# A gated delta rule on one core: where TensorE's outputs, first inverse products and gate projection stand in a step

## The chip, the cores and the metric

The kernel runs on one core of one Trainium2 chip, as one program that holds all five stages of a small sequence model. The metric is the device time of one execution in microseconds; less is better. Times are medians of several runs, and the profile is one execution more.

## The reference, cut to what matters

The input is 16 sequences of 512 tokens with 128 features. Four blocks with residuals follow each other: linear attention, a routed feed-forward layer, the gated delta rule, and attention with a capacity-bound mixture of experts. The change touches the delta rule alone:

```python
def _L1_attn_ref(x, W_in, W_ba, conv_w, dt_bias, A_log, norm_w, W_o):
    ...
    H, HD = (16, 64)
    ...
    qkvz = x @ W_in
    q, k, v, z = jnp.split(qkvz, 4, axis=-1)
    b, a = jnp.split(x @ W_ba, 2, axis=-1)
    ...
    qkv = jax.nn.silu(qkv).transpose(0, 2, 1)
    ...
    beta = jax.nn.sigmoid(b)
    g = -A * jax.nn.softplus(a + dt_bias)
    q = _l2norm(q) * HD ** (-0.5)
    k = _l2norm(k)
    ...
    def step(S, inp):
        qt, kt, vt, gt, bt = inp
        S = S * jnp.exp(gt)[..., None, None]
        pred = jnp.einsum('bhk,bhkv->bhv', kt, S)
        S = S + jnp.einsum('bhk,bhv->bhkv', kt, (vt - pred) * bt[..., None])
        o = jnp.einsum('bhk,bhkv->bhv', qt, S)
        return (S, o)
    ...
    y = y * jax.lax.rsqrt(jnp.mean(y * y, axis=-1, keepdims=True) + 1e-06)
    y = norm_w * y * jax.nn.silu(z)
    return y.reshape(Bb, Tt, KV) @ W_o
```

Between the projection and the silu stands a causal convolution over four tokens, for q, k and v. The state S is carried over the tokens of a sequence, for each of the 16 heads.

## The kernel before, in words

The kernel computes the delta rule in chunks of 64 tokens. Two sequences share the 128 partitions, so there are 8 pairs of sequences with 8 chunks each: 64 steps, written out one by one in `delta_phase`. Within a chunk the recurrence becomes a triangular system: with A the weighted products of keys with keys, the rows are solved by T, the inverse of (1 + A). T is built in three layers. POOL inverts the blocks of 16 rows (L1399 to L1409); TensorE then joins them to blocks of 32 (`fourths` L1617, `joined` L1626, `joined_back` L1635) and to the whole chunk (L1719 and L1729).

Each engine runs its own `iteration(p, u)` for every step, and what it does there for which chunk is fixed by the flags `now` (this chunk), `then` (the next), `far` (the one after) and `past` (the one before). The order of each engine's work is the order in which the code is written, and engines wait for each other by semaphores alone: `hold` on PE, SP and POOL, `wait_ge` on DVE and ACT. No scheduler moves anything. So in one step, TensorE (PE) in its order

- multiplies the state with the keys (L1601 into `d_pc`), then the next chunk's keys with keys and queries in two halves of heads (`kkq`, L1591). The second half waits for `o_ready`, as it overwrites the outputs that DVE reads;
- turns the query sums (L1655), convolves a block (`conv`, L1581; four of them, e = 0 to 3, stand in each step, each waiting for the filter on DVE that frees its place), and makes the first inverse products (`fourths`), which wait for tiles that SP loads (`ti_loaded`) and for `x_used`;
- projects v (L1607), with the other blocks of the convolution and the joining products among it, then L1719 and L1729 for the second layer, and the gate z (L1735) in two halves of 512 columns;
- sums the squares of the keys (L1650), solves (L1752), turns keys and outputs (L1642, L1771), updates the state (L1781), multiplies it with the queries (L1601 into `d_pa`), projects the outputs of the step before (L1790, the output projection), forms the outputs of this chunk (L1805), and sums the squares of the queries (L1650).

DVE weighs the key products (`weigh`, L1851 into `d_at`, L1853 into `d_qk`), runs the filter of the convolution (L1836, three operations a block), scales the turned keys (L1943 into `d_ktok`), adds the state, adds the output projection to the tokens (L1964, `x_used`) and adds the outputs (L1970, `o_ready`). ACT evacuates TensorE's sums: L1497 copies what L1719 made (`w5_ready`), L1506 what L1729 made (`tt_ready`). SP issues all DMAs in one queue: eight stores of `d_at`, one load for POOL, the stores and loads of the inverse's blocks (L1308 to L1325), and the tokens (L1301, L1330).

In PSUM, `d_pa` has two pairs of banks, A and B, that several products share in turn; `d_pb` holds the inverse's products, the sums and the output projection; `d_pc` holds the state products and the solution. The places of the waits follow from these shares.

In the profile each fp32 product of the program appears as two matmuls, each with a weight load (engine PEld); transposes appear once. "Products" below are the profile's matmuls.

Of the kernel before, what the change touches and what calls it, by code (L numbers as in the profile page):

```python
# [6 lines left out]
ALU = mybir.AluOpType  # L7
# [4 lines left out]
D = 128  # L12
# [713 lines left out]
DH, DHD, DJ = 16, 64, 8  # L726
TAPS = 4
# [286 lines left out]
def delta_phase(nc, x_in, x_out, h_t, gates, running, a_blocks, t_blocks, w_in, conv_t, norm_w, w_o):  # L1014
# [11 lines left out]
    HALVES = range(2)  # L1026
# [4 lines left out]
    with ExitStack() as ctx:  # L1031
# [57 lines left out]
        A, B = 0, 2  # L1089
# [15 lines left out]
        def cols(m):  # L1105
            return slice(512 * m, 512 * m + 512)
# [442 lines left out]
        def _(pe):  # L1549
# [55 lines left out]
            def project_v(u, m, taps):  # L1605
# [3 lines left out]
                if TAPS - 1 in taps:  # L1609
                    last.then_inc(sem("v_sum"), 1)  # L1610

            def fourths(u, m):

                for h in range(HH * m, HH * m + HH):
                    for b, w in BLOCKS:
                        rows = rows_of(b, w)
                        last = pe.matmul(pb[rows, 0, h * SB:(h + 1) * SB], at[rows, u % 2, h, HB * w:HB * w + HB],  # L1617
                                         ti[rows, h, HB:HB + SB], start=True, stop=True)
                return last
# [37 lines left out]
            def iteration(p, u):  # L1657
# [9 lines left out]
                if then:  # L1667
                    hold(sem("conv_done"), min(turns(p, u), CB * 2 * DJ * NQ // CB) if isinstance(p, int) else turns(p, u))
                    if past:
                        hold(sem("yT_ready"), i - 1)  # L1670
                        hold(sem("qs_taken"), carries(p, u - 1))
                    kkq(p, u + 1, 0)
                    if past:
                        hold(sem("o_ready"), i)
                    elif kept(u + 1):
                        hold(sem("kw_ready"), keeps(p, u + 1))
                    kkq(p, u + 1, 1)
# [2 lines left out]
                    turn_sums(1).then_inc(sem("q_sums_turned"), 1)  # L1680
                if cv:
                    conv(p, u, 0)
                if now:
                    hold(sem("ti_loaded"), 16 * 6 * (i + 1))
                    if past:
                        hold(sem("x_used"), i - 1 + X_AHEAD)
                    fourths(u, 0)
                    fourths(u, 1).then_inc(sem("w4_sum"), 1)
                if then:
                    if isinstance(p, int) and not now:  # L1690
                        pe.wait_ge(sem("weights_ready"), 1)
# [29 lines left out]
                    last.then_inc(sem("w5_sum"), 1)  # L1721
                if cv:
                    conv(p, u, 3)
                if now:
                    hold(sem("w5_ready"), i + 1)
                    hold(sem("tt4_ready"), i + 1)
                    for h in range(DH):
                        for b in SEQS:
                            last = pe.matmul(pb[rows_of(b, 0), 1, h * HB:(h + 1) * HB], w5[rows_of(b, 1), h, :],  # L1729
                                             tt[rows_of(b, 1), h, HB:CH], start=True, stop=True)  # L1730
                    last.then_inc(sem("t5_sum"), 1)
                if then:
                    hold(sem("v_taken"), 2 * k + 2)
                    for m in HALVES:
                        last = pe.matmul(pa[:, B + m, :], tokens_at(u + 1, TAPS - 1, swapped=m),  # L1735
                                         wz[:, cols(m)], start=True, stop=True)
                    last.then_inc(sem("z_sum"), 1)
                if far:
                    if now:
                        hold(sem("tt_ready"), i + 1)  # L1740
# [43 lines left out]
                if now and carried(u):  # L1784
                    hold(sem("yT_ready"), i)
                    against_state(u, queries, pa[:, A:A + 2, :], swapped=True).then_inc(sem("qs"), 1)
                if past:
                    hold(sem("yT_ready"), i)
                    for j in range(DJ):
                        last = pe.matmul(pb[:, 0, 0:D], yT[:, j, :], wo[:, j, :], start=(j == 0), stop=(j == DJ - 1))  # L1790
                    last.then_inc(sem("out_ready"), 1)
                if now:
                    if far and kept(u + 2):
                        hold(sem("kw_ready"), keeps(p, u + 2))
# [5 lines left out]
                    for x in range(HH):  # L1800
                        for m in HALVES:
                            h = HH * m + x
                            for b in SEQS:
# [2 lines left out]
                                                 qk[rows_of(b), u % 2, h, :], y[rows_of(b), h * DHD:(h + 1) * DHD],  # L1806
                                                 start=True, stop=True)
                    last.then_inc(sem("o_sum"), 1)
                if far:
                    hold(sem("n4_ready"), n + 1)  # L1810
                    hold(sem("q_squared"), n + 1)
                    sum_squares(1).then_inc(sem("q_summed"), 1)
# [4 lines left out]
        def _(dve):  # L1817
# [40 lines left out]
            def iteration(p, u):  # L1858
# [93 lines left out]
                if now and kept(u):  # L1952
# [4 lines left out]
                           .then_inc(sem("state_ready"), 1)  # L1957
                    else:
                        dve.tensor_copy(flat_state(state), added).then_inc(sem("state_ready"), 1)
                if past:  # L1960
                    dve.wait_ge(sem("out_ready"), i)
                    dve.wait_ge(sem("x_loaded"), 32 * i)
                    dve.wait_ge(sem("stored"), 32 * i)
                    dve.tensor_tensor(xo[:, :], xt[:, :], pb[:, 0, 0:D], ALU.add).then_inc(sem("x_used"), 1)  # L1964
                if now:
                    if carried(u):
                        dve.wait_ge(sem("qs_taken"), carries(p, u))
                    dve.wait_ge(sem("o_sum"), i + 1)
                    if carried(u):
                        last = dve.tensor_tensor(o[:, :], o[:, :], two(pa, B), ALU.add)  # L1970
                    else:
                        last = dve.tensor_copy(o[:, :], two(pa, B))
                    last.then_inc(sem("o_ready"), 1)
                made[part] += links[0]

            steps(dve, iteration)
# [730 lines left out]
```

## Time and profile before

| what | us |
|---|---|
| runs: lowest, median, highest of 3 | 4217.25, 4231.2, 4237.91 |
| the profiled execution, its own time | 4257.8 |
| its span, from the first instruction to the last | 4256.0 |
| busy: PE, DVE, ACT, POOL | 3447.0, 2962.8, 1981.2, 1731.2 |

An engine's busy time is the time in which it executes; an engine can be busy and still not set the pace, as it is an average over five stages. In a timeline a row is a run of equal instructions: its start, how long the run lasted, engine, source line, what it writes and reads, tile, how many, and in brackets how long the engine had been idle and what ended that. "issue" means that the engine waited for nothing that the profile shows. In the list of waits, a row gives who waited for whom, how long in total, how often and the longest.

### The profile page before, as it was taken

How to read it: one execution, taken by the hardware profiler on the slowest of the kernel's cores; microseconds unless marked ns; L12 is line 12 of the kernel's file. 1: busy time of each engine (PE TensorE's matmuls, PEld its weight loads, DVE VectorE, ACT ScalarE, POOL GpSimd, SP SyncE). 2: the span in 40 equal slices, each digit the busy share in tenths (PEclk: the TensorE clock that was granted, in tenths of full speed). 3: DMA queues.
4: the chain of work that ended last, by engine and by line, in shares of the span. 5: the costliest groups of instructions: out<-in, count | busy, mean ns of one | idle time of the engine just before them, and what ended most of it. 6: DMA issues, size and time to landing. Idle time of an engine off the chain costs nothing. (4 is left out here: it accounts for less than half of the span.)

```text
span 4256.0 us, 157279 instructions
## 1 busy us (share of the span) xinstructions
PE 3447.0 (81%) x66853; PEld 2400.4 (56%) x66853; DVE 2962.8 (70%) x5641; ACT 1981.2 (47%) x4087; POOL 1731.2 (41%) x2586
## 2 busy tenths in 40 slices
PE   5888888865379999999999999999999984888760
PEld 3555555534256666666666666666666663655530
DVE  4666676734367877777787778777777753588848
ACT  1322222225255555555555555555555532577740
POOL 1333333321046565566555555655556552000001
PEclk8999999975589999999999999999999986899975
DMA  0222222237222222222222222222222221011115
GB/s 28 49 51 52 52 53 47 57 56 82 75 39 50 56 56 52 55 53 53 54 54 53 55 47 55 53 55 55 55 52 55 51 39 60 20 26 29 29 22 156
DMA packets 718793, 222.34 MB, mean 52 GB/s; under 512 B 560849, under 2 KB 691865, under 8 KB 717721
## 3 DMA queue, kind: packets, MB, share of 16 engines
q1 hardware_dynamic: 718104, 212.29, 25.6%
q8 instruction: 538, 8.81, 0.9%
q14 instruction: 151, 1.23, 0.1%
HBM read 157.78 MB, written 54.29 MB: 50 GB/s over the span
## 5 line engine op out<-in xcount | busy, mean ns | idle before, releaser
L1836 DVE SCALAR_TENSOR_TENSOR d_acc<-d_pa,d_cq,d_acc 128x512 f32<-128x512 f32 x576 | 431.4, 749 | 39.2 <-ACT d_acc L1424 23.4
L1607 PE MATMUL d_pa<-d_wv,d_hs 128*128 128x512 f32 x768 | 419.5, 673 | 6.2 <-issue 4.8
L1401 POOL TENSOR_TENSOR d_prod<-d_ablk,d_tblk 128x15 f32<-128x15 f32 (+7 forms) x960 | 342.3, 357 | 183.5 <-DMA d_ablk<-a_blocks 110.7
L1405 POOL TENSOR_TENSOR d_tblk<-d_tblk,d_prod 128x28 f32<-128x28 f32 (+7 forms) x896 | 348.8, 389 | 70.1
L1391 POOL TENSOR_TENSOR d_f<-d_ms,d_mhalf 128x16 f32<-128x16 f32 x64 | 239.3, 3739 | 332.5 <-DVE d_ms L1890 332.5
L1386 POOL TENSOR_TENSOR d_dd<-d_dd,d_allowed 128x1024 f32<-128x1024 f32 x64 | 151.1, 2361 | 427.0 <-DVE d_dd L1869 427.0
L1581 PE MATMUL d_pa<-d_hq,d_wqk 128*128 128x259 f32 x768 | 228.0, 421 | 92.5 <-DVE d_acc L1836 65.6
L1424 ACT ACTIVATE d_acc<-d_pa,d_cq 128x512 f32<-128x512 f32 x192 | 132.0, 687 | 338.9 <-PE d_pa L1581 337.3
L266 POOL TENSOR_TENSOR a_act<-a_act,a_cws 128x512 f32<-128x512 f32 x128 | 160.6, 1269 | 277.6 <-DMA a_cws<-cw_rows 171.1
L1836 DVE SCALAR_TENSOR_TENSOR d_acc<-d_pc,d_cq,d_acc 128x512 f32<-128x512 f32 x192 | 144.2, 751 | 112.1 <-ACT d_acc L1424 107.5
L1383 POOL TENSOR_TENSOR d_nr<-d_n,d_half_power 128x16 f32<-128x16 f32 x64 | 192.3, 3004 | 71.8 <-DVE d_n L1929 71.4
L1607 PEld LDWEIGHTS d_pa<-d_wv,d_hs 128*128 128x128 f32 x768 | 142.2, 205 | 124.4 <-issue 115.8
L1581 PEld LDWEIGHTS d_pa<-d_hq,d_wqk 128*128 128x128 f32 x768 | 137.0, 198 | 126.2 <-issue 109.0
L300 ACT ACTIVATE a_sil<-a_gp 128x512 f32<-128x512 f32 x144 | 86.0, 598 | 262.4 <-PE a_gp L385 262.2
L387 PE MATMUL a_up<-a_bhT,a_wu 128*128 128x512 f32 x288 | 157.2, 628 | 61.8 <-DVE a_act L579 60.7
L2280 PE MATMUL e_xp<-e_w,e_yT 128*128 128x512 f32 x256 | 154.4, 688 | 47.3 <-ACT e_part L2166 47.3
L1442 ACT ACTIVATE d_kq<-d_acc 128x512 f32<-128x512 f32 x256 | 160.0, 625 | 64.3 <-DVE d_acc L1836 62.9
L2446 DVE TENSOR_REDUCE e_moe<-e_part 128x128 f32<-128x1152 f32 x64 | 136.5, 2133 | 64.2 <-ACT e_part L2166 56.6
L2166 ACT ACTIVATE e_part<-e_xp,e_rt 128x128 f32<-128x128 f32 x512 | 143.7, 358 | 67.2 <-PE e_xp L2280 65.9
L458 PE MATMUL a_gp<-a_wd,a_act 128*128 128x128 f32 x1152 | 164.8, 307 | 9.4 <-POOL a_act L266 5.9
L458 PEld LDWEIGHTS a_gp<-a_wd,a_act 128*128 128x128 f32 x1152 | 160.0, 222 | 17.6 <-issue 16.0
L385 PE MATMUL a_gp<-a_bhT,a_wg 128*128 128x512 f32 x288 | 165.2, 656 | 1.7 <-DVE a_xo L710 0.9
(387 smaller groups left out, 8693.7 us busy)
## 6 DMA issues: line engine op xcount, KB each, us to landing
a_cws<-cw_rows SPq DMA_DIRECT2D x32, 1024.0 KB, 10.1
d_dd<-running SPq DMA_DIRECT2D x128, 256.0 KB, 4.3
t_blocks<-d_tblk SPq DMA_DIRECT2D x128, 128.0 KB, 1.7
d_hs<-h_t SPq DMA_DIRECT2D x384, 32.0 KB, 2.8
a_blocks<-d_at SPq DMA_DIRECT2D x512, 16.0 KB, 1.8
d_ablk<-a_blocks SPq DMA_DIRECT2D x64, 128.0 KB
d_tt<-t_blocks SPq DMA_DIRECT2D x512, 16.0 KB
d_hn<-h_t SPq DMA_DIRECT2D x192, 32.0 KB, 2.0
```

The source lines that it names most:

```text
L266: pool.tensor_tensor(act_sb[:, b, :], act_sb[:, b, :], cws[:, m % 2, b, :], ALU.mult)\
L385: pe.matmul(gp[:, :], wg[:, b, :], bhT[:, m % 2, :], start=True, stop=True).then_inc(sem("gate_sum"), 1)
L387: pe.matmul(up[:, :], wu[:, b, :], bhT[:, m % 2, :], start=True, stop=True).then_inc(sem("up_sum"), 1)
L458: last = pe.matmul(gp[:, c * P:(c + 1) * P], act_sb[:, b, c * P:(c + 1) * P], wd[:, b, :], start=(b == 0), stop=(b == NB))
L1383: pool.tensor_tensor(nr[:, :], n4[:, :], half_power[:, :], ALU.pow).then_inc(sem("nr_ready"), 1)
L1391: pool.tensor_tensor(f[:, :], ms[:, :], mhalf[:, :], ALU.pow).then_inc(sem("f_ready"), 1)
L1401: link(pool.tensor_tensor(prod[:, 0:n, 0:s + 1], ablk[:, s, s + 1:SB].unsqueeze(2).to_broadcast([P, n, s + 1]), tblk[:, 0, s, 0:s + 1].uns ...
L1405: link(pool.tensor_tensor(tblk[:, 0, s + 1:SB, 0:s + 1], tblk[:, 0, s + 1:SB, 0:s + 1], prod[:, 0:n, 0:s + 1], ALU.subtract))
L1442: act.activation(kq[:, n, j, kind, :, :, :].rearrange("p c b t -> p b c t"), acc[:, e % 2, :].rearrange("p (b c t) -> p b c t", b=2, t=CH) ...
L1581: last = pe.matmul(raw(e)[:, b, 0:QH], wqk[:, col * P:(col + 1) * P], hq[:, n, b, :], start=True, stop=True)
L1607: last = pe.matmul(pa[:, B + m, :], tokens_at(u, t), wv[:, t, cols(m)], start=(t == 0), stop=(t == TAPS - 1))
L1836: last = dve.scalar_tensor_tensor(out=own, in0=raw(e)[:, :, t:t + QT], scalar=cq[:, t, col:col + 1], in1=own, op0=ALU.mult, op1=ALU.add)
```

## The change

Three places of TensorE's order are rewritten, and one of DVE's. First, the outputs of a chunk (L1805) stand ahead of the output projection (L1790); on DVE the addition of the outputs accordingly stands ahead of the addition to the tokens. Second, `fourths` moves from behind the first block of the convolution to between the two halves of `kkq`, with its two waits. Third, the gate projection becomes a function for one half of its columns; the first half, with the wait for `v_taken`, stands ahead of the products of L1729 and the second behind them. No instruction is added or taken away, and no wait either.

```diff
+            def project_z(u, m):
+                return pe.matmul(pa[:, B + m, :], tokens_at(u, TAPS - 1, swapped=m),
+                                 wz[:, cols(m)], start=True, stop=True)
...
                     kkq(p, u + 1, 0)
+                if now:
+                    hold(sem("ti_loaded"), 16 * 6 * (i + 1))
+                    if past:
+                        hold(sem("x_used"), i - 1 + X_AHEAD)
+                    fourths(u, 0)
+                    fourths(u, 1).then_inc(sem("w4_sum"), 1)
+                if then:
                     if past:
                         hold(sem("o_ready"), i)
...
                 if cv:
                     conv(p, u, 0)
-                if now:
-                    hold(sem("ti_loaded"), 16 * 6 * (i + 1))
-                    if past:
-                        hold(sem("x_used"), i - 1 + X_AHEAD)
-                    fourths(u, 0)
-                    fourths(u, 1).then_inc(sem("w4_sum"), 1)
...
                 if cv:
                     conv(p, u, 3)
+                if then:
+                    hold(sem("v_taken"), 2 * k + 2)
+                    project_z(u + 1, 0)
                 if now:
                     hold(sem("w5_ready"), i + 1)
...
                 if then:
-                    hold(sem("v_taken"), 2 * k + 2)
-                    for m in HALVES:
-                        last = pe.matmul(pa[:, B + m, :], tokens_at(u + 1, TAPS - 1, swapped=m),
-                                         wz[:, cols(m)], start=True, stop=True)
-                    last.then_inc(sem("z_sum"), 1)
+                    project_z(u + 1, 1).then_inc(sem("z_sum"), 1)
...
-                if past:
-                    hold(sem("yT_ready"), i)
-                    for j in range(DJ):
-                        last = pe.matmul(pb[:, 0, 0:D], yT[:, j, :], wo[:, j, :], start=(j == 0), stop=(j == DJ - 1))
-                    last.then_inc(sem("out_ready"), 1)
                 if now:
                     if far and kept(u + 2):
...
                     last.then_inc(sem("o_sum"), 1)
+                if past:
+                    hold(sem("yT_ready"), i)
+                    for j in range(DJ):
+                        last = pe.matmul(pb[:, 0, 0:D], yT[:, j, :], wo[:, j, :], start=(j == 0), stop=(j == DJ - 1))
+                    last.then_inc(sem("out_ready"), 1)
```

On DVE, the four lines that end in `x_used` (L1960 to L1964) move behind the ones that end in `o_ready` (L1965 to L1973).

TensorE's order at the end of one step and the start of the next, before. L1790 is the output projection, L1805 the outputs, L1591 the key products, L1617 `fourths`:

```order
L1601 MATMUL d_pa<-d_state,d_kq 64x64 x32
L1790 MATMUL d_pb<-d_wo,d_yT 128x128 x8
L1805 MATMUL d_pa<-d_y,d_qk 64x64 x32
L1650 MATMUL d_pb<-d_sqT,d_of_head 32x128 x8
L1601 MATMUL d_pc<-d_state,d_kq 64x64 x32
L1591 MATMUL d_pa<-d_kq 64x128 x32
L1655 MATMUL d_pb<-d_ident,d_sums 128x128
L1581 MATMUL d_pa<-d_hq,d_wqk 128x259 x2
L1617 MATMUL d_pb<-d_ti,d_at 32x16 x64
L1607 MATMUL d_pa<-d_wv,d_hs 128x512 x3
```

The same place with the change. L1804 are now the outputs, L1811 the output projection, L1621 `fourths`:

```order
L1601 MATMUL d_pa<-d_state,d_kq 64x64 x32
L1804 MATMUL d_pa<-d_y,d_qk 64x64 x32
L1811 MATMUL d_pb<-d_wo,d_yT 128x128 x8
L1654 MATMUL d_pb<-d_sqT,d_of_head 32x128 x8
L1601 MATMUL d_pc<-d_state,d_kq 64x64 x32
L1591 MATMUL d_pa<-d_kq 64x128 x16
L1621 MATMUL d_pb<-d_ti,d_at 32x16 x64
L1591 MATMUL d_pa<-d_kq 64x128 x16
L1659 MATMUL d_pb<-d_ident,d_sums 128x128
L1581 MATMUL d_pa<-d_hq,d_wqk 128x259 x2
L1607 MATMUL d_pa<-d_wv,d_hs 128x512 x3
```

The outputs stand next to the products of state and queries, and `fourths` between two halves of 16 key products; the convolution is behind them.

TensorE's order in the middle of a step, before. L1581 is the last block of the convolution, L1729 the second layer's last products, L1735 the gate projection:

```order
L1719 MATMUL d_pb<-d_ti,d_at 32x32 x32
L1581 MATMUL d_pa<-d_hq,d_wqk 128x259 x2
L1729 MATMUL d_pb<-d_tt,d_w 32x32 x32
L1735 MATMUL d_pa<-d_wz,d_hn 128x512 x2
L1650 MATMUL d_pb<-d_sqT,d_of_head 32x128 x8
```

And with the change, where L1613 is the gate projection, L1737 the second layer's last products and L1654 the sums of squares:

```order
L1724 MATMUL d_pb<-d_ti,d_at 32x32 x32
L1581 MATMUL d_pa<-d_hq,d_wqk 128x259 x2
L1613 MATMUL d_pa<-d_wz,d_hn 128x512
L1737 MATMUL d_pb<-d_tt,d_w 32x32 x32
L1613 MATMUL d_pa<-d_wz,d_hn 128x512
L1654 MATMUL d_pb<-d_sqT,d_of_head 32x128 x8
```

One of the two gate products stands ahead of the second layer's last products, and one is left between these and the sums of squares.

## Rows read from the trace of the kernel before

**Rows 1.** The page: its first line, and the instruction queue's packets, MB, share.
```profile
span 4256.0 us, 157279 instructions
...
q8 instruction: 538, 8.81, 0.9%
```
**Rows 2.** Tile d_at: runs, ns shortest/median/longest, first and last start, shape.
```profile
L1851 DVE TENSOR_TENSOR d_at<-d_dd,d_pa x128: 675/686/690, 1201.2 to 3496.1; 128x512 f32<-128x512 f32 x128
```
**Rows 3.** PE's waits from 1200 to 3560 us: total us, times, longest us.
```profile
PE d_pb L1617 <- issue: 45.5, 27, 2.5
PE d_pb L1729 <- ACT d_w L1497: 34.8, 64, 1.5
PE d_pa L1591 <- issue: 22.3, 25, 1.9
...
PE d_pa L1581 <- DVE d_qk L1853: 21.8, 47, 1.0
...
PE d_pb L1617 <- DMA d_ti<-t_blocks: 2.7, 4, 1.4
```
**Rows 4.** PE's timeline in a step that was held up: start us, us, what.
```profile
2430.52 0.43 PE L1591 MATMUL d_pa<-d_kq 64*64 64x128 f32 x3 [0.30 <-issue]
2430.89 0.33 PE L1655 MATMUL d_pb<-d_ident,d_sums 128*128 128x128 f32 x1
2431.11 1.11 PE L1581 MATMUL d_pa<-d_hq,d_wqk 128*128 128x259 f32 x4
2432.15 1.16 PE L1617 MATMUL d_pb<-d_ti,d_at 32*32 32x16 f32 x117
2435.38 0.30 PE L1617 MATMUL d_pb<-d_ti,d_at 32*32 32x16 f32 x11 [2.07 <-issue]
2435.69 4.26 PE L1607 MATMUL d_pa<-d_wv,d_hs 128*128 128x512 f32 x6
```
**Rows 5.** Busy us by engine, granted clock (0.61), DMA share, GB/s of a stretch.
```profile
2436.00:2440.00 4.00, 4.00 (x7) 1.64 (x6) 3.93 (x6) 1.25 (x1) 2.38 (x1) 0.61 0.31 50
```
**Rows 6.** PE's timeline, end of one undisturbed step and the next.
```profile
2459.57 1.16 PE L1781 MATMUL d_pc<-d_y,d_ktok 64*64 64x64 f32 x64
2460.96 1.16 PE L1601 MATMUL d_pa<-d_state,d_kq 64*64 64x64 f32 x64 [0.24 <-ACT d_yT L1530]
2462.06 2.05 PE L1790 MATMUL d_pb<-d_wo,d_yT 128*128 128x128 f32 x16
2464.04 1.16 PE L1805 MATMUL d_pa<-d_y,d_qk 64*64 64x64 f32 x64
...
2465.96 1.16 PE L1601 MATMUL d_pc<-d_state,d_kq 64*64 64x64 f32 x64 [0.18 <-DVE d_state L1956]
2467.09 2.22 PE L1591 MATMUL d_pa<-d_kq 64*64 64x128 f32 x64
...
2469.93 1.11 PE L1581 MATMUL d_pa<-d_hq,d_wqk 128*128 128x259 f32 x4 [0.36 <-DVE d_qk L1853]
2470.97 1.30 PE L1617 MATMUL d_pb<-d_ti,d_at 32*32 32x16 f32 x128
2472.29 2.81 PE L1607 MATMUL d_pa<-d_wv,d_hs 128*128 128x512 f32 x6
...
2485.23 1.14 PE L1581 MATMUL d_pa<-d_hq,d_wqk 128*128 128x259 f32 x4
2486.84 1.20 PE L1729 MATMUL d_pb<-d_tt,d_w 32*32 32x32 f32 x64 [0.46 <-ACT d_w L1497]
2487.97 1.98 PE L1735 MATMUL d_pa<-d_wz,d_hn 128*128 128x512 f32 x4
```
**Rows 7.** ACT's timeline of the same step: the copy of what L1729 made.
```profile
2488.07 1.19 ACT L1506 ACTIVATE d_tt<-d_pb 32x512 f32<-32x512 f32 x2 [0.30 <-PE d_pb L1729]
```
**Rows 8.** DVE's timeline of the same steps: the turned keys, the third filter block.
```profile
2460.86 1.23 DVE L1943 TENSOR_TENSOR d_ktok<-d_pa,d_wr 128x1024 f32<-128x1024 f32 x1 [0.73 <-PE d_pc L1781]
...
2482.32 2.32 DVE L1836 SCALAR_TENSOR_TENSOR d_acc<-d_pa,d_cq,d_acc 128x512 f32<-128x512 f32 x3
```

More of the change, by code:

```diff
@@ L1959, in iteration @@
                         dve.tensor_copy(flat_state(state), added).then_inc(sem("state_ready"), 1)
[L1960 to L1964, printed above, removed]
                 if now:
@@ L1973, in iteration @@
                     last.then_inc(sem("o_ready"), 1)
+                if past:
+                    dve.wait_ge(sem("out_ready"), i)
+                    dve.wait_ge(sem("x_loaded"), 32 * i)
+                    dve.wait_ge(sem("stored"), 32 * i)
+                    dve.tensor_tensor(xo[:, :], xt[:, :], pb[:, 0, 0:D], ALU.add).then_inc(sem("x_used"), 1)
                 made[part] += links[0]
```

## The prediction

> **What bounds the kernel now.** The page was read first: a span of 4256.0 us, and beside the data a queue of instructions, 538 packets with 8.81 MB [rows 1]. Then the times of the row that starts each step of the delta stage: its 128 runs (two a step, 64 steps) start from 1201.2 to 3496.1 us; less the two operations of 0.68 us that lie between a step's first and second, a step takes (3496.1 - 1.3 - 1201.2) / 63 = 36.4 us [rows 2]. All three edits lie in that stage. Then the waits of PE in it [rows 3]: L1729 waits 34.8 us for ACT and L1581 21.8 us for DVE, but L1617 and L1591 sit idle 45.5 + 22.3 = 67.8 us for "issue", that is, for nothing that a semaphore shows. The timelines of a step that was held up [rows 4] and of one that was not [rows 6] tell the two kinds apart. In the undisturbed step PE runs its products one behind another with gaps of 0.18 to 0.46 us: PE sets the pace.
>
> **What the "issue" gaps are.** In [rows 4] PE stops inside a run of equal products, with 3 of 64 key products left and again after 117 of 128 in L1617, where no wait stands in the code. Between the ends of the two gaps lie 3 + 1 + 4 + 117 = 125 products, so 250 instructions with their weight loads, and a few waits. The instruction queue moved 8.81 MB / 538 = 16.4 KB a packet [rows 1]. I read this as PE's program coming in packets of about 125 products, and PE standing still when the next has not come. From the end of one gap to the end of the next are 2435.38 - 2430.52 = 4.86 us: what a packet takes when the one before it has only just arrived. PE ran that packet in 4.86 - 2.07 = 2.79 us and waited 2.07.
> By the Trainium skill's page "Runtime: NRT & Kernel Launch", section "Instruction fetch mechanics", the program is refilled in blocks of 256 instructions, and crossing a block costs little, "mostly hidden". The size agrees with these rows; "hidden" does not, with 67.8 us of gaps. By that rule the term for packets below would be nothing, and the sum with it.
>
> **The change, part by part.**
> *Gate projection split.* Now the products L1729 wait 0.46 us for ACT (34.8 us over 64 steps) [rows 3, 6]. Half of the gate projection, 1.98 / 2 = 0.99 us, comes in front of them and covers that. But only the other half is left behind them, where ACT's copy L1506 has to end before the next sums of squares may start: the copy starts 0.10 us after the projection does and runs 1.19 [rows 6, 7], so it ends 1.29 us in, against 0.99 of cover. A new wait of 0.3 us and a release's delay takes the old one's place. Bounds: -34.8 (copy in time) to +9 us (0.6 us where 0.46 was). I take 0.
> *Outputs ahead of the output projection.* The outputs (L1805) overwrite what DVE's L1943 reads, from 2460.86 to 2462.09 [rows 8]. Today the 2 us of the output projection (L1790) hide that; now the products ahead of them end at 2462.06 [rows 6], so the outputs wait 0.03 us and a release's delay, perhaps 0.3. In return the wait of 0.18 us for the state at the step's end goes, since all behind is that much later. DVE's two additions swap places too, with the same sum. The token load and store on SP wait for the later of the two; SP's next work waits for the key products, which come later still. Bounds -0.18 x 64 = -12 and 0.3 x 64 = +19 us; I take 0.
> *First inverse products between the key halves.* The convolution L1581 waits 0.36 us for DVE (21.8 us in all); the 1.30 us of L1617 ahead of it cover that. What pays: the second key half ends 1.3 us later, and with it all that DVE does from its second weighting to the third filter block. That block ends at 2482.32 + 2.32 = 2484.64 [rows 8], 0.59 us ahead of the convolution at 2485.23 that waits for it [rows 6]. With the wait gone that convolution could start 0.36 us earlier, and DVE is up to 1.3 us later: a wait of up to 1.3 + 0.36 - 0.59 = 1.07. SP's stores of the weighted keys, queued behind that weighting, move with it. L1617 also waits for DVE's addition to the tokens, now the later of DVE's two; the state products and the first key half, 1.13 + 1.11 us, run before PE asks for it, so this costs nothing. Bounds -21.8 and (1.07 - 0.36) x 64 = +45 us; I take 0, between the two. So the waits that the trace names are moved, and in sum nothing is gained.
> *Where the dense products stand.* This decides. Now L1617, 128 products in 1.30 us, has the slow convolution (4 products, 1.11 us and 0.36 of waiting) ahead of it and the value projection (6 products in 2.81 us) behind it [rows 6]. Only some packet borders fall so that PE has to wait: 27 waits at L1617 and 25 at L1591 in 64 steps [rows 3]. After the change, 64 state products (1.13 us from their start to the next), 32 key products (half of 2.22), L1617 (1.30) and 32 key products stand in a row: 256 products in 4.65 us. Wherever the borders fall, one whole packet lies in these 256, and PE gets through it in 2.3 us, where 4.86 were needed. So PE waits here in each step: I take the 2.07 us of [rows 4] for each, 64 x 2.07 = 132 us, against the 67.8 us that stand there now: **+64 us**. Bounds: the mean of today's gaps at these lines, 67.8 / 52 = 1.3 us, gives 83 - 68 = +15; the longest, 2.5, gives 160 - 68 = +92.
> A second row of dense products arises where the outputs move: L1781, L1601 and L1805 are 192 products, from 2459.57 to 2462.06 and 1.16 us more, 3.7 us in all; now the output projection (16 products in 2.05 us) stands among them. A whole packet fits there in about half of the steps (192 - 125 = 67 of 125 places), and what is ahead of it is slow, so much has already come. I take 0.3 us for 32 steps, **+10 us**; bounds 0 and 32 x 2.07 = +66.
> *The clock after a gap.* Behind the gap the granted clock averaged 0.61 from 2436 to 2440 [rows 5], so the lower of its two levels, 1.2 GHz, held for most of it, and six products L1607 took 4.26 us [rows 4] instead of 2.81 [rows 6]: 1.45 more. If each of the 37 steps without a gap at L1617 got that: +54 us; none: 0. I take 0, as other work stands behind the gap now, and leave the 54 to the range.
> **Sum:** 0 + 0 + 0 + 64 + 10 + 0 = +74 us. The profiled execution took 4257.8 us (span 4256.0), so it would take 4332; it lay 26.6 above the runs' median of 4231.2, which becomes **4305 us**.
>
> **The rivals.**
> *Faster: the named waits go, and nothing follows them.* -34.8 - 12 - 21.8 = -69 gives 4162 us. It needs ACT's copy and DVE's filter in time and the packets no later. For it: each wait gets more work in front of it than it lasts. Against it: 0.99 us of cover for a copy of 1.29, and the 67.8 us of gaps. Chance 0.10.
> *No change: the packets cost what they cost now.* If a packet is asked for so early that only today's borders hurt, the 67.8 us stay, the waits come out at 0, and the time is 4231 us. For it: 37 of 64 steps passed L1617 without a gap. Against it: the new row of products holds a whole packet at any border. Chance 0.14. (The skill's rule for packets would keep that time.)
> *Slower by another way: the inverse's round trip.* L1617 reads tiles that come back by DMA from a chain which starts with the weighted keys of the step before. They are wanted 2.8 us earlier in the step (2470.97, and then 2467.09 + 1.11), while the weighting comes 1.3 us later. Today these products waited 4 times for this DMA, up to 1.4 us [rows 3]. If a third of the steps then wait 1.4 us and the packets are as now, +30 us gives 4261. It decides once the tiles land later than the first key half. Chance 0.08.
>
> **How the numbers follow.** The forecast has 0.68. A measurement of this kernel tells about 0.5%, 21 us, from no change: 4210 to 4252. Faster 0.10, the same 0.14, slower 0.68 + 0.08 = 0.76. The forecast's own range: packets at +15 give 4246, at +92 and +66 they give 4389. Down to 4215 the range takes in most of the case without a change; left out are the faster rival and the tails, with most of what the clock could add: 4215 to 4390.
>
> **What would show it.** Right: PE's "issue" at the moved products and the key products well over 67.8 us, with gaps in most steps; a wait of 0.3 to 0.6 us at the first sums of squares for ACT's copy; none left at the products behind the gate's first half nor at the first convolution; outputs waiting about 0.2 us for DVE; the last convolution waiting for DVE. Wrong: a step of 36.4 us or less, "issue" no larger, or the moved products waiting for DMA rather than "issue".

## The result, and the profile after

Over all runs the changed kernel took 4345.29 us (median of 4, 4331.76 to 4353.53), the kernel before 4224.27 beside it (median of 4, 4217.25 to 4237.91): a ratio of 1.0289 with a 95% interval of 1.0261 to 1.0316, so 121 us slower. Forecast were 4305 us, 74 above the median of that time. The first line of the page, and of its part on the instruction queue:

```profile
span 4351.5 us, 157279 instructions
...
q8 instruction: 538, 8.81, 0.8%
```

As many packets as before [rows 1]. The row that starts each step, as [rows 2]:

```profile
L1855 DVE TENSOR_TENSOR d_at<-d_dd,d_pa x128: 673/687/690, 1187.1 to 3589.8; 128x512 f32<-128x512 f32 x128
```

A step takes (3589.8 - 1.3 - 1187.1) / 63 = 38.1 us, where it took 36.4. The stretch from the first of these rows to the last, "the stage" from here on, by busy time (columns: length, busy us of PE, PEld, DVE, ACT and POOL, granted clock, DMA share, GB/s), of the kernel before and then of the change:

```profile
1201.20:3496.10 2294.90, 2119.28 (x56564) 1521.14 (x56560) 1748.81 (x2413) 1270.20 (x2101) 1329.69 (x2203) 0.97 0.29 53
```

```profile
1187.10:3589.80 2402.70, 2156.85 (x56649) 1557.63 (x56639) 1745.88 (x2413) 1273.74 (x2101) 1314.16 (x2203) 0.95 0.27 51
```

The stage is 107.8 us longer. PE's idle time in it grew from 2294.9 - 2119.3 = 175.6 to 245.8 us (+70.2), and the same work kept PE busy 37.6 us longer, at a granted clock of 0.95 in place of 0.97. The profiled execution of before was a long one of its kernel, as the prediction says. An experiment below with the same order of work (shift128) has a stage of 2273.5 us, 2102.1 of it busy; against that one the change is 129.2 us longer, 54.8 of it busy.

PE's waits from 1200 to 3660 us, as [rows 3] (L1621 is `fourths`, L1654 the sums of squares behind the gate, L1804 the outputs, L1811 the output projection, L1737 the second layer's last products):

```profile
PE d_pb L1621 <- issue: 77.9, 57, 2.5
PE d_pb L1654 <- ACT d_tt L1506: 39.5, 62, 0.7
PE d_pa L1591 <- issue: 26.4, 17, 2.2
PE d_pa L1804 <- DVE d_ktok L1947: 22.6, 41, 1.7
...
PE d_pb L1639 <- issue: 13.1, 14, 1.6
PE d_pa L1804 <- issue: 12.7, 14, 2.2
PE d_pa L1607 <- DVE d_qk L1857: 11.1, 22, 1.2
PE d_pb L1621 <- DMA d_ti<-t_blocks: 9.8, 3, 6.7
...
PE d_pb L1737 <- ACT d_w L1497: 3.6, 5, 1.5
...
PE d_pa L1581 <- DVE d_acc L1840: 2.3, 2, 1.9
```

The two costliest named waits of before are gone or nearly so (L1729 for ACT 34.8, now 3.6; L1581 for `d_qk` 21.8, now not in the list), and each has a successor: L1654 waits 39.5 us for ACT's copy, and 11.1 us of the wait for `d_qk` stand at the value projection. The outputs wait 22.6 us for DVE, as nothing slow is ahead of them any more. "Issue" at the inverse and key products went from 67.8 to 104.3 us. PE's timeline in one of the steps:

```profile
2473.07 0.43 PE L1621 MATMUL d_pb<-d_ti,d_at 32*32 32x16 f32 x28
2474.08 1.02 PE L1621 MATMUL d_pb<-d_ti,d_at 32*32 32x16 f32 x100 [0.58 <-issue]
2475.02 1.09 PE L1591 MATMUL d_pa<-d_kq 64*64 64x128 f32 x28
2477.99 0.69 PE L1591 MATMUL d_pa<-d_kq 64*64 64x128 f32 x4 [1.87 <-issue]
2478.61 0.47 PE L1659 MATMUL d_pb<-d_ident,d_sums 128*128 128x128 f32 x1
2478.88 1.94 PE L1581 MATMUL d_pa<-d_hq,d_wqk 128*128 128x259 f32 x4
```

From the end of the first gap to the end of the second lie 100 + 28 = 128 products, with their weight loads and one wait 256 instructions, in 2477.99 - 2474.08 = 3.91 us. Behind them the convolution's block takes 1.94 us, in [rows 6] 1.11. The granted clock of the 7 us behind the second gap, and of 7 us ahead of it, is the third number from the right:

```profile
2478.00:2485.00 7.00, 7.00 (x16) 3.81 (x17) 6.21 (x10) 3.86 (x4) 1.97 (x1) 0.58 0.22 21
2460.00:2467.00 7.00, 5.58 (x161) 5.01 (x153) 3.68 (x9) 4.68 (x11) 5.05 (x9) 1.00 0.23 52
```

So a step with such gaps pays twice: for the gaps, and at the lower level of the clock, 1.2 GHz, for most of the slow products behind them.

### The profile page after: what moved, and what is told of

Its sections match the earlier page's. It is cut to its first block and busy times, and to the rows that moved or that the text cites. A ratio compares the mean times of both kernels' runs of the same rounds, so it can differ in the third digit from the quotient of the medians.

```text
span 4351.5 us, 157279 instructions
## 1 busy us (share of the span) xinstructions
PE 3481.6 (80%) x66853; PEld 2436.5 (56%) x66853; DVE 2959.6 (68%) x5641; ACT 1983.9 (46%) x4087; POOL 1714.5 (39%) x2586
## 5 line engine op out<-in xcount | busy, mean ns | idle before, releaser
L1607 PE MATMUL d_pa<-d_wv,d_hs 128*128 128x512 f32 x768 | 412.7, 663 | 11.2 <-DVE d_qk L1857 11.1
L1405 POOL TENSOR_TENSOR d_tblk<-d_tblk,d_prod 128x28 f32<-128x28 f32 (+7 forms) x896 | 337.6, 377 | 70.2
L1581 PE MATMUL d_pa<-d_hq,d_wqk 128*128 128x259 f32 x768 | 251.5, 456 | 76.1 <-DVE d_acc L1840 67.3
L1855 DVE TENSOR_TENSOR d_at<-d_dd,d_pa 128x512 f32<-128x512 f32 x128 | 88.0, 687 | 248.7 <-PE d_pa L1591 247.9
L1581 PEld LDWEIGHTS d_pa<-d_hq,d_wqk 128*128 128x128 f32 x768 | 157.4, 227 | 108.1 <-issue 85.9
L387 PE MATMUL a_up<-a_bhT,a_wu 128*128 128x512 f32 x288 | 153.2, 613 | 63.3 <-DVE a_act L579 62.6
L1591 PE MATMUL d_pa<-d_kq 64*64 64x128 f32 x4096 | 171.7, 305 | 26.7 <-issue 26.4
```

Source lines behind the costliest of these rows:

```text
L1405: link(pool.tensor_tensor(tblk[:, 0, s + 1:SB, 0:s + 1], tblk[:, 0, s + 1:SB, 0:s + 1], prod[:, 0:n, 0:s + 1], ALU.subtract))
L1581: last = pe.matmul(raw(e)[:, b, 0:QH], wqk[:, col * P:(col + 1) * P], hq[:, n, b, :], start=True, stop=True)
L1591: last = pe.matmul(pa[rows_of(b), (B if m else A) + g, (j % 4) * P:(j % 4 + 1) * P] .rearrange("p (a t) -> p a t", a=2), keys(u, pair_of(g ...
L1607: last = pe.matmul(pa[:, B + m, :], tokens_at(u, t), wv[:, t, cols(m)], start=(t == 0), stop=(t == TAPS - 1))
```

## The experiments

Each is the kernel before, or the change, edited as shown; the diffs are cut to what matters. "Issue" is that of the inverse and key products together; busy and idle are PE's in the stage.

| run | ratio to before (95%) | issue | busy | idle |
|---|---|---|---|---|
| before | 1 | 67.8 | 2119.3 | 175.6 |
| the change | 1.0289 (1.0261 to 1.0316) | 104.3 | 2156.9 | 245.8 |
| first_alone | 1.0327 (1.0300 to 1.0353) | 127.2 | 2183.1 | 233.4 |
| out_alone | 0.9981 (0.9965 to 0.9997) | 40.5 | 2101.4 | 177.0 |
| gate_alone | 1.0007 (0.9997 to 1.0017) | 67.4 | 2101.4 | 182.9 |
| undo_first | 0.9986 (0.9967 to 1.0005) | 36.9 | 2091.1 | 180.1 |
| shift128 | 1.0001 (0.9983 to 1.0019) | 62.7 | 2102.1 | 171.4 |
| spread | 0.9981 (0.9965 to 0.9997) | 22.8 | 2099.5 | 165.9 |
| out_tap1 | 0.9944 (0.9926 to 0.9963) | 23.2 | 2108.6 | 162.4 |
| out_mid_tap | 0.9941 (0.9919 to 0.9964) | 25.6 | 2105.8 | 161.6 |
| half_moved | 0.9996 (0.9975 to 1.0017) | 45.3 | 2100.9 | 180.9 |
| split_row | 1.0146 (1.0101 to 1.0190) | 82.3 | 2138.7 | 215.8 |
| behind_keys | 1.0145 (1.0099 to 1.0191) | 78.9 | 2135.4 | 216.7 |
| conv_between | 1.0505 (1.0470 to 1.0540) | 91.5 | 2188.1 | 313.9 |

### One part of the change at a time

**first_alone**: the kernel before, with only this part of the diff.

```diff
                     kkq(p, u + 1, 0)
+                if now:
+                    hold(sem("ti_loaded"), 16 * 6 * (i + 1))
+                    if past:
+                        hold(sem("x_used"), i - 1 + X_AHEAD)
+                    fourths(u, 0)
+                    fourths(u, 1).then_inc(sem("w4_sum"), 1)
...
                     conv(p, u, 0)
-                if now:
...
-                    fourths(u, 1).then_inc(sem("w4_sum"), 1)
```

> Only the first inverse products stand between the key halves; outputs and gate as before. Packet theory: nearly the whole loss is here, +70 to +110 us against the kernel before, with PE's issue gaps at the first inverse products and the key products at 95 us or more (67.8 before; 104.3 with all three edits), in most steps. Theory of the named waits (the three edits' waits moved by turns, round trip of the inverse): the moved products cost no more than +20 us, the rest comes from the other two edits.

It took 4380.73 us (median of 4) against 4238.66: +3.27%, more than the whole change. PE's waits in the stage:

```profile
PE d_pb L1617 <- issue: 91.6, 57, 2.7
PE d_pa L1591 <- issue: 35.6, 26, 2.4
```

So the loss lies in the moved inverse products, and the other two parts take some of it back. It is larger than expected: the gaps came out as expected (127.2 us), and with them PE was busy 2183.1 us where it was 2119.3.

**out_alone**: the outputs ahead of the output projection, on PE and on DVE, as in the change; nothing else.

```diff
-                if past:
-                    hold(sem("yT_ready"), i)
...
-                    last.then_inc(sem("out_ready"), 1)
...
                     last.then_inc(sem("o_sum"), 1)
+                if past:
+                    hold(sem("yT_ready"), i)
...
+                    last.then_inc(sem("out_ready"), 1)
...
```

> Only the outputs stand ahead of the output projection, on DVE too. Packet theory: a wait of about 0.3 us a step for DVE's scaled keys at the outputs (22.6 us with all edits), the state wait of 0.18 us gone, and some 10 us of issue gaps newly at the outputs, but fewer at the key products, as the output projection now stands nearer to them: -10 to +20 us. Theory of the named waits: +10 to +30 us, all of it the wait for the scaled keys.

4228.64 us (median of 12), a ratio of 0.9981: a gain that is just clear of none, 8 us. The waits that the prediction priced are there, larger than priced, and so is the new row of dense products; the inverse products' gaps pay for them (29.4 us at L1617, before 45.5 [rows 3]).

```profile
PE d_pb L1617 <- issue: 29.4, 18, 2.8
...
PE d_pa L1800 <- DVE d_ktok L1943: 22.5, 40, 1.7
...
PE d_pa L1800 <- issue: 13.6, 17, 2.0
```

**gate_alone**: the gate projection in two halves, one ahead of L1729's products; nothing else.

```diff
+                if then:
+                    hold(sem("v_taken"), 2 * k + 2)
+                    pe.matmul(pa[:, B, :], tokens_at(u + 1, TAPS - 1, swapped=0), wz[:, cols(0)], start=True, stop=True)
                 if now:
                     hold(sem("w5_ready"), i + 1)
...
-                    hold(sem("v_taken"), 2 * k + 2)
-                    for m in HALVES:
...
+                    pe.matmul(pa[:, B + 1, :], tokens_at(u + 1, TAPS - 1, swapped=1), wz[:, cols(1)],
+                              start=True, stop=True).then_inc(sem("z_sum"), 1)
```

> Only the gate projection is split. Both theories: the wait of 34.8 us for ACT ahead of the second layer's last products goes, and one of 0.6 us a step, some 39 us, for ACT's copy comes at the sums of squares: -5 to +10 us. If the split as such were good and only its neighbours spoilt it: -30 us.

4242.04 us (median of 11), a ratio of 1.0007: nothing gained, as the wait changed its place.

```profile
PE d_pb L1650 <- ACT d_tt L1506: 39.2, 62, 0.7
```

**undo_first**: both of these parts together, with the inverse products where they were before (its diff is the two above).

> The change with its second edit undone: outputs ahead of the output projection and the gate split, the first inverse products where they were. Packet theory: the loss is gone, -10 to +10 us against the kernel before, and the issue gaps at the first inverse products and the key products are some 40 us as with the outputs alone. If the loss needed the edits together: still +40 us.

4232.68 us (median of 10), 0.9986: the loss is gone, with 36.9 us of "issue" in place of 104.3.

### Are the gaps the program's packets?

**shift128**: the kernel before, and 128 instructions more on PE ahead of the stage, half a packet. Order, waits and work are the same.

```diff
+            for _ in range(128):
+                pe.sem_inc(sem("passed"))
```

> The kernel before with 128 semaphore increments of PE ahead of the whole stage, nothing else. Packet theory: every packet border moves 128 instructions, 64 products, forward in the code: the gap that stood after 117 of 128 products of L1617 at 2435.38 us stands after 53 of 128 of the same step, those after 96 and 125 after 32 and 61, and no gap stands where one stood before; as the borders drift through the step anyway, the sum of the gaps and the time stay within 0.5%. Rival (the gaps come from what PE meets at that place of the step, such as the DMA load or the clock): the gaps stay after 112 to 125 of 128 in the same steps.

4237.71 us (median of 10) against 4239.04: the time stands, and so does the sum of the gaps (45.5 us at the inverse products, 29 gaps where 27 stood). But they stand in other steps. The step of [rows 4], which was held up, and the next, which was not [rows 6], are now (L1593 are the key products, L1619 the inverse products):

```profile
2418.85 1.26 PE L1619 MATMUL d_pb<-d_ti,d_at 32*32 32x16 f32 x128
...
2454.22 1.19 PE L1619 MATMUL d_pb<-d_ti,d_at 32*32 32x16 f32 x121
2456.92 0.30 PE L1619 MATMUL d_pb<-d_ti,d_at 32*32 32x16 f32 x7 [1.50 <-issue]
```

Of the 27 steps that were held up at these products before, four are held up again, three of them near the end. No wait, place or resource of the kernel moved by the 128 increments; the borders of the packets did. The rival is refuted. One detail of the expectation missed: the gap did not move to another product of the same step but out of these products, since the border that now falls there follows a slower packet.

The traces show the packets directly too. In the kernel before, PE's recorded instructions are 137,911, or 538.7 times 256, and queue 8 brought 538 packets of 16,384 bytes [rows 1]. Take every stop of over 0.2 us inside a run of equal products in the stage, and count PE's instructions in the order of their starts: 66 of 67 stops in the kernel before, 66 of 67 in shift128 (the one left over is in the first step in both) and all 101 of the change stand at the same place of a block of 256, within two instructions. Each of these ended 1.2 to 1.7 us after a packet of queue 8 had landed, and at none of the 453 borders in the change's stage did PE go on sooner than that.

**spread**: the kernel before, with the inverse products cut in two halves and two taps of the value projection between them.

```diff
                     fourths(u, 0)
-                    fourths(u, 1).then_inc(sem("w4_sum"), 1)
+                    if not then:
+                        fourths(u, 1).then_inc(sem("w4_sum"), 1)
...
-                    project_v(u + 1, 0, range(TAPS))
+                    project_v(u + 1, 0, range(0, 2))
+                    if now:
+                        fourths(u, 1).then_inc(sem("w4_sum"), 1)
+                    project_v(u + 1, 0, range(2, TAPS))
```

> The opposite of the change: the kernel before with the first inverse products cut in two by half of the value projection (4 of its 8 matmuls, 1.8 us), so that no 128 dense products stand in a row there. Packet theory: the issue gaps at these products fall from 45.5 us to 10 to 25, those at the key products stay at some 22, and with some clock given back the time falls by 20 to 60 us, though DVE gets these products 1.8 us later and the last convolution may wait 0.5 us a step for it (30 us back). Theory of the named waits: no gain from the gaps, and the later products cost up to +60 us.

4228.8 us (median of 12), 0.9981. The gaps at L1617 went, further than expected (4.2 us for 10 to 25); the time gained 8 us where 20 to 60 were expected. The second half comes late, and with it DVE's filter, and the tiles' DMA is waited for instead:

```profile
PE d_pa L1581 <- DVE d_acc L1840: 44.0, 102, 1.6
...
PE d_pb L1617 <- DMA d_ti<-t_blocks: 23.0, 16, 3.8
...
PE d_pb L1617 <- issue: 4.2, 9, 0.9
```

### What of the move makes the loss

**half_moved**: the change, with the second 64 of the 128 inverse products back behind the convolution's first block.

```diff
                     fourths(u, 0)
-                    fourths(u, 1).then_inc(sem("w4_sum"), 1)
...
                     conv(p, u, 0)
+                if now:
+                    fourths(u, 1).then_inc(sem("w4_sum"), 1)
```

> The change as it is, but only the first 64 of the 128 first inverse products (of each step) stand between the two halves of the key products; the other 64 go back behind the first block of the convolution. Now 192 products of the dense kind stand in a row (64 state products, 32 key products, 64, 32), the convolution, and 64 more. Theory of the packets: a whole packet of 128 products lies in 192 for about half of the borders (64 of 128), so the gaps fall between those of the kernel before and those of the change: 'issue' at the first inverse products and the key products together about 85 us (67.8 before, 104.3 with the change), steps about 37.2 us, time about 4290 (+1.2 to +2.2%). Rival, the place of the wait for DVE's weights (o_ready, the second key half late by the work in front of it) makes the loss: it comes down with the delay of the second key half, which is half as long, and 'issue' stays at 104. Second rival, the loss is of cutting the key products in two at all: then the time is that of the change, 4345, within 0.3%.

4225.55 us (median of 10), 0.9996: half of the move costs nothing. This was expected by none of the three: "issue" fell to 45.3 us, under that of before, where half of the loss was looked for. The prediction's measure, how many dense products stand in a row, is therefore not what counts.

```profile
PE d_pb L1621 <- issue: 33.7, 41, 1.8
...
PE d_pa L1591 <- issue: 11.6, 15, 2.3
```

There are more gaps (56, before 52), but short ones. Nor is half of the move free in each of its parts: against undo_first, which differs by this half alone, the convolution's wait for `d_qk` went (18.2 us, now 0.2), and 8 us more of gaps and 12 us more of waiting for the tiles' DMA (8.4, now 20.4) came. Two runs keep the 256 in a row and change what lies next to what.

**split_row**: as half_moved, but the second 64 stand directly behind the second key half.

```diff
                     fourths(u, 0)
-                    fourths(u, 1).then_inc(sem("w4_sum"), 1)
...
                     kkq(p, u + 1, 1)
+                if now:
+                    fourths(u, 1).then_inc(sem("w4_sum"), 1)
```

> The change as it is, but the second 64 of the first inverse products stand behind the second key half, ahead of the convolution: 64 state products, 32 key products, 64 inverse products, 32 key products, 64 inverse products, the same 256 in a row as in the change. Reading by the length of the row (the prediction's): a whole packet lies in it at every border, so the gaps stay: 'issue' at the inverse and key products about 104 us, time +2.4 to +3%. Rival reading, by the quickest 128 products in succession: with the change these are the inverse products, 1.3 us; here no 128 are quicker than 96 inverse and 32 key products, about 2.1 us, so each gap is up to 0.8 us shorter: 'issue' 50 to 80, time +0.3 to +1.5%. Rival by the place of the second key half (late by what stands in front of it): half as late as in the change, as with half of the products moved, so within 0.4% of the kernel before.

**behind_keys**: as the change, but all 128 stand directly behind the second key half, and the convolution behind them.

```diff
-                if now:
-                    hold(sem("ti_loaded"), 16 * 6 * (i + 1))
...
-                    fourths(u, 1).then_inc(sem("w4_sum"), 1)
...
                     kkq(p, u + 1, 1)
+                if now:
+                    hold(sem("ti_loaded"), 16 * 6 * (i + 1))
...
+                    fourths(u, 1).then_inc(sem("w4_sum"), 1)
```

> The change as it is, but all 128 first inverse products stand behind the second key half and the transposition is behind them, ahead of the first block of the convolution: the second key half comes as early as in the kernel before, and 256 products still stand in a row. Theory of the packets, by the length of the row or by its quickest 128 (1.3 us, as in the change): 'issue' at the inverse and key products 85 to 110 us, the clock's share of the stage near 0.95, time +2 to +3.2%. Rival, the second key half's delay makes the loss: with it gone, 'issue' 50 to 68 and the time within 0.5% of the kernel before, or faster.

4303.19 and 4297.17 us (medians of 4 each) against 4237.21: both lose 1.45%, half of the change's loss, though 256 dense products stand in a row in each. The length of the row is refuted a second time. In split_row the time is as the reading by the quickest products expected, and "issue" just above it (82.3 for 50 to 80 us). In behind_keys neither did: the loss did not stay whole, nor go. PE's waits of behind_keys:

```profile
PE d_pb L1621 <- issue: 69.7, 57, 2.4
...
PE d_pa L1591 <- issue: 9.2, 14, 1.3
```

The second key half comes as early there as before, and yet three quarters of the gaps of the change are left: its delay does not make these. Whether it has a part in the half of the loss that went, this run does not show. A reading that fits all of these: what counts is how fast PE is through the 128 products behind each place at which a packet can begin. Of the places in this part of a step, by the undisturbed durations, those with under 2.2 us for the next 128 products are 0 with half moved, 5 before, 37 and 40 in these two and 80 in the change; the losses are 0, 0, 1.5, 1.5 and 2.9%. The bound of 2.2 was chosen with the results at hand, so it was put to a test.

**conv_between**: the change, with the convolution's first block between the inverse products and the second key half.

```diff
                     fourths(u, 1).then_inc(sem("w4_sum"), 1)
+                if cv:
+                    conv(p, u, 0)
...
-                if cv:
-                    conv(p, u, 0)
```

> The change as it is, but the first block of the convolution (4 slow products, 1.04 us) stands directly behind the first inverse products, ahead of the second key half. Two readings are left of why behind_keys lost half of what the change loses. By the packets' own time: count, over the places at which a packet can begin in this part of a step, those after which the next 128 products take under 2.2 us, by the undisturbed durations: 5 in the kernel before, none with half of the products moved, 37 in split_row, 40 in behind_keys, 80 in the change, against losses of 0, 0, 1.5, 1.5 and 2.9%. Here there are 51, so a loss of 1.4 to 2.3%, with 'issue' at the inverse and key products between 75 and 100 us. Rival, the delay of the second key half makes the other half of the loss: it is now 2.3 us late where the change makes it 1.3, so the loss is larger than the change's, 3% or more, and waits for DVE (second weighting, filter) show where the value projection and the later blocks stand. By the length of the row (224 products, a whole packet at 96 of 128 borders) the loss would be 2.2%.

4446.06 us (median of 4) against 4231.82: +5.05%, the slowest of all. The gaps came out as the reading expected (91.5 for 75 to 100 us), the time did not. In every step stands a wait that the edit made and that the first reading had left out: the convolution's block had stood between the second key half and the value projection, which waits for DVE's weighting of that half.

```profile
PE d_pb L1621 <- issue: 81.2, 57, 2.4
PE d_pa L1607 <- DVE d_qk L1857: 75.0, 64, 1.6
```

It is a wait of the kind that the rival expected, 75.0 of the 207.1 us by which the stage grew; it shows what covered the weighting, and does not tell a delay of the key half from a cover taken away. Of the rest, 138.3 - 75.0 = 63.3 us are idle and 68.8 us are PE busy for longer. That the loss is larger than 1.4 to 2.3% even without the wait stays unexplained in its size; the clock's part, as large as the gaps', is what the reading left out.

### A version that beats both

**out_tap1**: out_alone, with the inverse products cut in two halves by one tap of the value projection (spread's edit with `range(0, 1)`).

> Outputs ahead of the output projection, and the first inverse products cut in two by one tap of the value projection (2 matmuls, 0.9 us) instead of two taps. Packet theory: gaps at L1617 about 10 us (4.2 with two taps, 29.4 with the outputs alone), the wait of the convolutions for DVE's filter, 44 us with two taps, about halved as DVE gets its products 0.9 us later rather than 1.8: -20 to -40 us against the kernel before. If the two gains do not add: -10 us as each alone.

**out_mid_tap**: out_alone, with the first 64 inverse products ahead of the convolution's first block, and the second 64 behind one tap of the value projection.

```diff
-                if cv:
-                    conv(p, u, 0)
...
                     fourths(u, 0)
-                    fourths(u, 1).then_inc(sem("w4_sum"), 1)
+                if cv:
+                    conv(p, u, 0)
+                if now and not then:
+                    fourths(u, 1).then_inc(sem("w4_sum"), 1)
...
-                    project_v(u + 1, 0, range(TAPS))
+                    project_v(u + 1, 0, range(0, 1))
+                    if now:
+                        fourths(u, 1).then_inc(sem("w4_sum"), 1)
+                    project_v(u + 1, 0, range(1, TAPS))
```

> Outputs ahead of the output projection; the first half of the first inverse products ahead of the first convolution, whose wait of 21.8 us for DVE it covers, and the second half behind the first tap of the value projection, so that DVE gets them 0.5 us later than before. Packet theory: the 21.8 us go, the convolutions wait some 15 us for DVE, gaps at L1617 20 to 30 us as 64 of them now follow the key products directly: -20 to -50 us. If denser products ahead of the convolution cost more than that wait: 0 to +20 us.

4217.79 (median of 8) and 4217.94 us (median of 7) against 4239.04: 0.9944 and 0.9941, 0.6% faster than the kernel before, both near the low end of the gain expected. In out_mid_tap the first 64 cover the convolution's wait for `d_qk` (3.6 us are left of 21.8), which is what the change meant to do with all 128, without the long gaps:

```profile
PE d_pb L1617 <- issue: 15.4, 29, 1.3
PE d_pb L1617 <- DMA d_ti<-t_blocks: 13.7, 6, 5.1
...
PE d_pa L1591 <- issue: 10.2, 14, 1.3
```

## Why the prediction held, and where it did not

- **The packets decide: shown.** shift128 moves the gaps with the borders, the stops stand at the borders and end behind a packet's landing, undo_first takes the loss away, first_alone has it whole. The rival without a change falls with that. The Trainium skill's page "Runtime: NRT & Kernel Launch", section "Instruction fetch mechanics", gives blocks of 256 instructions, and the trace agrees (128 products with their weight loads and a wait between two gaps). It calls the cost of crossing one "mostly hidden"; here the measurement differs: 22.8 to 127.2 us of "issue" stand at the same products, by where they are placed.
- **The packets' term was 64 us, and measured 36.5** (104.3 - 67.8). The step that failed is "PE waits here in each step: I take the 2.07 us of [rows 4] for each": there are 57 + 17 = 74 gaps in 64 steps, but of 1.4 us in the mean. The packet of [rows 4] took 4.86 us; at the change's 101 stops over 0.2 us the time from one border to the end of the stop at the next was 3.8 us in the median (2.8 to 6.8). The measure behind it, a row of 256 that holds a whole packet, failed too: split_row and behind_keys have that row at half of the loss.
- **The clock's term was 0 and measured 37.6 us** in the profiles' stages (54.8 against shift128's). Its bounds, 0 to 54, were about right; the reason for taking 0, that "other work stands behind the gap now", was wrong: the key products' second half is short, and the slow products follow within a few us at 0.58.
- **The outputs' dense row was 10 us, and measured 12.7** at L1804: 14 gaps, where 32 short ones were assumed.
- **The named waits were taken as 0 in sum.** The gate: L1654 waits 0.6 us as foreseen, 39.5 for 34.8, and gate_alone shows no gain. The outputs: 22.6 us for DVE in place of up to 19; the wait for the state shrank from 6.9 to 0.9 us as foreseen. The first products: the convolution's 21.8 us went, but the last convolution did not wait for DVE (2.3 us), as the prediction said it would; the delay shows at the value projection instead, 11.1 us.
- **The rival by the inverse's round trip** shows as 9.8 us in 3 waits, and not in a third of the steps.
- **The sum** was +74 us, all of it "issue". The stage grew by 107.8 us: all "issue" rows of PE together by 54 (86.3 to 140.7), what is left of the idle time, the named waits, by 70.2 - 54 = 16, and the busy time by 37.6. So 20 us too much of "issue" stood against 54 too little of the clock and the waits; that the total came within 34 us is in part luck.

What stays open is the size of a gap. The time of the 128 products behind a border roughly ranks the runs in which the inverse products move, but it does not say why out_alone and undo_first, with these products in their old place, have 40.5 and 36.9 us of gaps there instead of 67.8, nor why first_alone has 127.2 where the change, with the same order at these products, has 104.3; and conv_between's time did not follow from it. Nor does a run separate the clock's part from the gaps.

## What to carry to other kernels

"Issue" time inside a run of equal small products is a place to look at by itself: adding some 100 idle instructions ahead of the stage tells whether it is the program's packets, since the gaps then move and the time stands. Before small products are moved next to other small products to cover a wait, work out how long the quickest 128 products in succession would take with the move, and leave something slow among them: half of the products moved cost nothing here, all of them 2.9%. And a wait that is covered from the front usually has a successor behind it, so price the next work in that engine's order, as for the gate's copy here.

## What the runs showed of the hardware

A packet of PE's program, 128 products with their weight loads, took 3.91 us from the end of one gap to the end of the next when PE had already waited for the one before, and 2.8 to 6.8 us at the change's 101 stops; PE can run its quickest 128 products in 1.30 us [rows 6]. The Trainium skill's page "Advanced Engine Details and Errata", section "ISA Cache", says that an engine holds two lines of 256 instructions. The traces agree: in the stages before and after, the packet for the next border began to move 1.2 and 1.1 us (medians) after PE had passed the last one, and none until 3.2 us after the border before that. The second surprise is the clock: behind a gap of 1.87 us the granted clock was 0.58 for the next 7 us, and over the stage PE was busy 38 us longer with the same products, about half as much as the idle time that came with it.
